# A four-stage language-model tower on one core: position and score matmuls as pairs of 64-row tiles, ranks by one comparison a tile

## The chip, the core and the metric

The kernel runs on one core of a Trainium2 chip. The metric is the device time of one execution in microseconds; the lower, the better. The core has a matmul engine (TensorE, PE in the profile), VectorE (DVE), ScalarE (ACT), GpSimd (POOL), and SyncE (SP), which here issues most transfers.

## The reference

Sixteen sequences of 512 tokens, model width 256, all in float32. A sequence passes three blocks, each added to its input:

- token block: `hashed = (prev * 263 + ids) % 262144`, a row of 128 from the table, times `proj_w`, gives `h` (512 x 256).
- position block, on the layer norm of `h`: `avg = cumsum(x) / (1..512)`; for each of 16 heads of 16 channels `pc = avg @ W_pe + b_pe` gives 31 values and 31 gates; `energy = stt + sigmoid(gate) * dyn`; softmax over the 31 taps; a causal convolution of `avg` with these 31 taps per token and head; `@ W_fc.T + residual`, layer norm, gamma and beta.
- a block on a selection, on the layer norm of the result: `scores = x @ w_router`, the 128 best tokens (of equal scores the earlier), attention over these with 16 heads of 16 and a causal mask, a gated MLP (width 682), the result put back in their rows.

```python
att = jnp.einsum('bqhd,bkhd->bhqk', q, k) / math.sqrt(HD)
att = jnp.where(mask, -jnp.inf, att)
att = jax.nn.softmax(att, axis=-1)
```

## The kernel before, in words

Everything of a sequence is held as four tiles of 128 tokens (index j). The kernel is a pipeline of four stages over sequences. In step t, sequence t is embedded, normed and averaged (s0), sequence t-1 does position energies, softmax and convolution (s1), t-2 selection and attention scores (s2), t-3 the rest of attention, MLP and output (s3). Each engine has its own hand-written order of calls for a step (`step`), in which a call may stand one step later than on another engine; semaphores bind them. `schedule` writes steps 0 to 4 out, runs steps 5 to 14 as a loop of five passes of two steps, and writes 15 to 18 out.

PSUM is eight banks: `xb` (two), used in turn by `embt`, `project`, `running` (the cumulative sum), `avg_by_token` and `position`; `tb` (two) for the transposed taps (`band_t`); `cb` for the convolution (`convolve`, column tiles of 32) and `w_fc`; `bb` (three) for everything of the selected tokens, from `pick_rows` to `put_back`, where `pick_rows` of the next sequence waits until the last rows of this one are added (`finish`).

What the change touches:

- `position(s, n)` (L1308 to L1320), eight calls a sequence: token tile n // 2, heads of half n % 2. `avg_t` holds channels on partitions; one f32 matmul over 128 rows with `pe_w`, which is zero outside a head's own 16 rows, gives 8 heads x 62 = 496 columns; a bf16 matmul of three rows adds the bias. Bank n % 2 of `xb`. `tanh(s, n)` (ScalarE, L662) takes the 248 gate columns, `product(s, n)` (VectorE, L913) multiplies into `en`.
- then `add_stt` (GpSimd), `tap_max` (VectorE), `sub_max` (GpSimd), `exp` (ScalarE), `tap_sum` (VectorE), `normalise` (GpSimd) per token tile; `send_band` writes the taps to DRAM and `load_rows` reads them back skewed.
- `mask_keys(s, g)` (GpSimd, L545) and `attend(s, g)` (TensorE, L1404), four calls a sequence: the keys of 128 channels are copied four times, each copy zero outside one head, and one f32 matmul over 128 rows gives the scores of four heads; a bf16 matmul adds the causal mask. Banks `bb[g % 2]`. `att_max`, `att_exp`, `att_rec`, `norm_att`, `att_t` follow, group by group.
- `count_above(s, p, j)` (L995): the rank of each token among 512 by up to three comparisons (greater, greater or equal for earlier tiles, equal under a mask in its own), summed in `select`.
- `variance` (L865), `norm1` (L884), `rms1b` (L1043), with the epsilon, source of `xln` and source of `hn`.

On the path from `w_out` to the MLP lie `xat_out`, `rms2`, the GpSimd power `rms`, `rms2b`, `turn(s, 1)`, `h2t`, `up`. In VectorE's order `centre`, `join` and `stats3` of s1 stand between `att_max` and the products of s0.

Of the kernel before, what the change touches and what calls it, by code (L numbers as in the profile page):

```python
# [16 lines left out]
def lm_tower_kernel(  # L17
# [31 lines left out]
    P = 128  # L49
# [7 lines left out]
    HH = H // 2  # L57
    BL = 32
# [24 lines left out]
    with ctx:  # L83
# [13 lines left out]
        eq_mask = sb("eq_mask", [P, P])  # L97
        inv = sb("inv", [P, L])
        iota = sb("iota", [P, P])
        head_mask = sb("head_mask", [P, 8])  # L100
        part = sb("part", [P, 4])
        causal = sb("causal", [P, 4, P], bf16)
        proj = sb("proj", [P, D])
        pe_w = sb("pe_w", [P, 2, HH, K])
        pe_row = sb("pe_row", [P, 2 * K])
        bias_row = sb("bias_row", [3, 2 * K])
        bias_part = sb("bias_part", [3, 3, 2 * K])
        bias_bf = sb("bias_bf", [3, 2, 2 * K], bf16)
        bias3 = sb("bias3", [3, 2, HH, K], bf16)
        ones3 = sb("ones3", [3, P], bf16)  # L110
# [21 lines left out]
        mv1 = sb("mv1", [P, NT, 2])  # L132
# [19 lines left out]
        mv2 = sb("mv2", [P, NT, 2])  # L152
# [3 lines left out]
        mv3 = sb("mv3", [P, NT, 2])  # L156
# [9 lines left out]
        junk_eq = sb("junk_eq", [P, P])  # L166
# [4 lines left out]
        counts = sb("counts", [P, NT, 3])  # L171
# [11 lines left out]
        k_m = sb("k_m", [P, 2, 8, P])  # L183
# [27 lines left out]
        pset = sem("pset")  # L211
        setup_done = sem("setup_done")
# [49 lines left out]
        cnt_r = sem("cnt_r")  # L262
# [52 lines left out]

        def settle(eng):

            eng.nop(nofuse=True)
# [9 lines left out]
        def _(sp):  # L328
# [18 lines left out]
            load(w_front, bias_row[:], bass.AP(b_pe.tensor, 0, [[0, 3], [1, 2 * K]]))  # L347
            load(w_front, stt_b[:], bcast(stt, H * K))
# [23 lines left out]
            sp.wait_ge(pset, 6)  # L372
# [51 lines left out]
            def load_scores(s):  # L424
                sp.wait_ge(sc_out, 16 * s + 16)
                settle(sp)
                if some(11 * s):
                    sp.wait_ge(cnt_r, 11 * s)
# [9 lines left out]
            def step(t, p, on):  # L438

                s0, s1, s2, s3 = t, t - 1, t - 2, t - 3  # L440
                if on[2]:
                    send_band(s2, 3)
                    load_rows(s2, 1)
                if on[1]:
                    send_avg(s1)
                    load_windows(s1)
                if on[2]:
                    send_scores(s2)
                    load_scores(s2)
                if on[1]:  # L450
                    send_band(s1, 0)
                    send_band(s1, 1)
                    load_rows(s1, 0)
                if on[3]:
                    store(s3, 0)
                    store(s3, 1)
                if on[1]:
                    send_band(s1, 2)
# [6 lines left out]
        def _(gp):  # L465
# [29 lines left out]
            def add_stt(s, j):  # L495
                gp.wait_ge(prod_r, 8 * s + 2 * j + 2)
# [48 lines left out]
            def mask_keys(s, g):  # L545

                a, m = g // 2, 4 * (g % 2)
                if g == 0:
# [1103 lines left out]
```

## Time and profile before

| | us |
|---|---|
| median of 3 runs | 1098.18 (1094.17 to 1099.13) |
| profiled execution | 1092.59 |
| its span, first to last instruction | 1090.8 |
| TensorE matmuls busy | 898.6 |
| VectorE busy | 738.7 |
| GpSimd busy | 559.2 |
| ScalarE busy | 445.7 |
| mean granted clock of TensorE | 0.945 |

Durations below come from the profiled execution. "Busy" is the union of an engine's instructions. An f32 matmul shows as two records. A granted clock of 1.00 is 2.4 GHz, 0.50 is 1.2 GHz. A line number is that of the source; copies of ScalarE all carry the line of their helper, L634.

### The profile page before, as it was taken

The numbers are of one execution on the slowest core, as the hardware profiler recorded it, in microseconds if no ns is written. First come the engines' busy times: TensorE is split into PE (matmuls) and PEld (weight loads), VectorE is DVE, ScalarE is ACT, GpSimd is POOL, SyncE is SP. The second block draws the span as 40 slices with busy tenths as digits, with TensorE's granted clock in tenths as the row PEclk, the third lists the DMA queues.
The fourth block names the chain that finished last, engine by engine and source line by source line (L and its number), as shares of the span: only waits on it lengthen the run. The fifth ranks groups of instructions, "written<-read, shape, count | busy, mean of one in ns | idle before, by whom it ended". The sixth has DMA issues, their size and how long they took to land.

```text
span 1090.8 us, 25222 instructions
## 1 busy us (share of the span) xinstructions
PE 898.6 (82%) x8498; PEld 625.9 (57%) x8529; DVE 738.7 (68%) x2228; ACT 445.7 (41%) x1314; POOL 559.2 (51%) x538
## 2 busy tenths in 40 slices
PE   1867889898988879898888888888798889897656
PEld 1352647575665647566574656657475656656535
DVE  5437577877758667786677776686777868684531
ACT  1232454535344443535245352434435453534231
POOL 3544655557364644646465554646455564544230
PEclk9677899999999989999899998999899999999797
DMA  5454436343524535352353534254363425244000
GB/s 190 100 145 107 117 76 177 69 148 84 143 74 110 139 65 164 79 143 79 95 136 84 167 70 127 69 136 117 71 174 69 146 69 146 79 126 117 10 20 20
DMA packets 88080, 116.10 MB, mean 106 GB/s; under 512 B 7398, under 2 KB 67600, under 8 KB 87952
## 3 DMA queue, kind: packets, MB, share of 16 engines
q1 hardware_dynamic: 85904, 110.22, 38.0%
q0 software_dynamic: 2048, 4.20, 1.5%
q8 instruction: 78, 1.28, 0.5%
q14 instruction: 50, 0.41, 0.1%
HBM read 63.47 MB, written 50.92 MB: 105 GB/s over the span
## 4 chain that ended last, share of the span: by engine, by line
issue 27%; PE 23%; POOL 18%; DMA 15%; DVE 11%; SPq 3%; ACT 2%; another core or an unknown queue 1%; POOLq 0%; DVEq 0%; ACTq 0%
DMA rows<-band_scratch 8%; DMA band_scratch<-taps 6%; POOL en L497 5%; POOL taps L512 5%; POOL en L504 4%; PE cb L1345 3%; PE tb L1329 3%; PE bb L1462 3%; PE xb L1295 3%; PE cb L1354 3%; PE xb L1317 3%; SPq L413 2%; POOL at L558 2%; PE bb L1414 2%; DVE v L940 1%
## 5 line engine op out<-in xcount | busy, mean ns | idle before, releaser
L1317 PE MATMUL xb<-pe_w,avg_t 128*128 128x496 f32 x256 | 146.3, 655 | 19.4 <-ACT avg_n L634 12.4
L497 POOL TENSOR_TENSOR en<-en,stt_b 128x496 f32<-128x496 f32 x64 | 79.1, 1235 | 141.2 <-DVE en L918 140.9
L1462 PE MATMUL bb<-h_t,w 128*128 128x128 f32 x768 | 108.5, 300 | 22.6 <-issue 13.7
L558 POOL TENSOR_TENSOR at<-at,arec 128x512 f32<-128x512 f32 x64 | 68.7, 1074 | 106.6 <-DVE arec L1057 106.6
L1462 PEld LDWEIGHTS bb<-h_t,w 128*128 128x128 f32 x768 | 99.8, 210 | 33.6 <-issue 22.7
L1052 DVE TENSOR_REDUCE amax<-bb 128x4 f32<-128x512 f32 x64 | 44.0, 687 | 108.2 <-remote 103.3
L731 ACT ACTIVATE at<-bb,amax 128x128 f32<-128x128 f32 x256 | 90.7, 372 | 44.9 <-DVE amax L1052 44.4
L666 ACT ACTIVATE th<-xb 128x248 f32<-128x248 f32 x128 | 48.6, 380 | 147.5 <-PE xb L1319 147.5
L1329 PE MATMUL tb<-eye,rows 128*128 128x128 f32 x512 | 70.7, 282 | 31.5 <-DMA rows<-band_scratch 26.1
L512 POOL TENSOR_TENSOR taps<-en,recs 128x496 f32<-128x496 f32 x64 | 65.4, 1022 | 46.4 <-DVE recs L932 46.4
L504 POOL TENSOR_TENSOR en<-en,mx 128x496 f32<-128x496 f32 x64 | 65.2, 1019 | 46.8 <-DVE mx L926 46.2
L634 ACT ACTIVATE cols<-tb 128x512 f32<-128x512 f32 x128 | 71.4, 596 | 41.1 <-PE tb L1329 40.0
L1329 PEld LDWEIGHTS tb<-eye,rows 128*128 128x128 f32 x512 | 56.8, 143 | 47.9 <-DMA rows<-band_scratch 27.0
L918 DVE SCALAR_TENSOR_TENSOR en<-th,xb 128x248 f32<-128x248 f32 x128 | 51.3, 401 | 45.2 <-ACT th L666 32.7
L1345 PEld LDWEIGHTS cb<-cols,win 128*32 128x32 f32 x4096 | 70.6, 160 | 18.1 <-issue 13.0
L1345 PE MATMUL cb<-cols,win 128*32 128x32 f32 x4096 | 77.6, 229 | 3.8 <-DVE v L940 2.6
L552 POOL TENSOR_TENSOR k_m<-k_t,head_mask 128x512 f32<-128x512 f32 x64 | 66.4, 1050 | 27.8 <-ACT k_t L634 27.8
L475 POOL DMA_INDIRECT emb<-in_embed,idx_now x64 | 62.2, 972 | 22.2 <-issue 17.1
L1319 PEld LDWEIGHTS xb<-bias,ones 3*128 3x128 bf16 x128 | 11.7, 91 | 102.7 <-issue 102.7
L1414 PE MATMUL bb<-k_m,q_t 128*128 128x512 f32 x128 | 69.3, 623 | 0.1
L1354 PE MATMUL cb<-fc,conv_t 128*128 128x256 f32 x256 | 66.3, 381 | 3.1 <-ACT conv_t L634 1.5
L1317 PEld LDWEIGHTS xb<-pe_w,avg_t 128*128 128x128 f32 x256 | 43.3, 202 | 40.0 <-ACT avg_n L634 16.3
(148 smaller groups left out, 1973.9 us busy)
## 6 DMA issues: line engine op xcount, KB each, us to landing
band_scratch<-taps SPq DMA_DIRECT2D x64, 512.5 KB, 3.9
rows<-band_scratch SPq DMA_DIRECT2D x128, 256.0 KB, 4.5
win<-avg_scratch SPq DMA_DIRECT2D x32, 512.0 KB, 6.5
avg_scratch<-avg_n SPq DMA_DIRECT2D x32, 256.0 KB, 2.5
out<-base SPq DMA_DIRECT2D x32, 256.0 KB, 3.3
sc_row<-score_scratch SPq DMA_DIRECT2D x16, 256.0 KB, 3.6
w<-in_w_t SPq DMA_DIRECT2D x2, 682.0 KB
emb<-in_embed,idx_now POOLq DMA_INDIRECT x64
```

The source lines that it names most:

```text
L497: G.tensor_tensor(en[:, j, :], en[:, j, :], stt_b[:], ALU.add).then_inc(sttadd_r, 1)
L504: G.tensor_tensor(by_head(en[:, j, :]), by_head(en[:, j, :]), mx[:, j, :].unsqueeze(2).to_broadcast([P, H, K]), ALU.subtract)\
L512: G.tensor_tensor(taps[:, j, 0:ROW].rearrange("p (h k) -> p h k", k=WIN)[:, :, 0:K], by_head(en[:, j, :]), recs[:, j, :].unsqueeze(2).to_b ...
L558: G.tensor_tensor(at[:, g % 2, :, :], at[:, g % 2, :, :], arec[:, 4 * g:4 * g + 4].unsqueeze(2).to_broadcast([P, 4, P]), ALU.mult)\
L634: A.activation(dst, src, ACT.Copy if not kw else ACT.Identity, **kw).then_inc(name, 1)
L731: A.activation(at[:, g % 2, c, :], bb[g % 2][:, c * P:(c + 1) * P], ACT.Exp, bias=amax[:, 4 * g + c:4 * g + c + 1], accum_out=asum[:, 4 * ...
L1317: T.matmul(dst, avg_t[:, a, j * P:(j + 1) * P], pe_w[:].rearrange("p a h k -> p (a h k)"), start=True, stop=False)
L1329: m = T.transpose(tb[b][:, c * P:(c + 1) * P], rows[:, j, (4 * b + c) * P:(4 * b + c + 1) * P], eye[:])
L1345: m = T.matmul(cb[32 * c:32 * c + 32, 0, a * P + q * BL:a * P + (q + 1) * BL], win_rows[:, j * QB + q, :, g], cols[:, j % 2, g, q * BL:(q ...
L1354: m = T.matmul(cb[:, 1, :], conv_t[:, j % 2, a, :], fc[:, a, :], start=(a == 0), stop=(a == 1))
L1414: T.matmul(dst, q_t[:, g // 2, :], k_m[:, g // 2, 4 * (g % 2):4 * (g % 2) + 4, :] .rearrange("p a b -> p (a b)"), start=True, stop=False)
L1462: m = T.matmul(bb[w][:, c * P:(c + 1) * P], (w1, w2)[w][:, k, f * P:(f + 1) * P], h_t[:, k, :], start=(k == 0), stop=(k == 1))
```

## The change

`position` and `attend` no longer contract over 128 rows. The 128 channels are halved: rows 0 to 63 (four heads) and rows 64 to 127 (four heads) are two tiles of the array, placed by `tile_position`, and write two banks. For `position`, one call a token tile covers both channel halves a = 0, 1; `xb[:, r]` then holds 8 heads, values in columns 0 to 247 and gates in 248 to 495. Both banks are filled by one call, so there is one buffer; one tanh and one product, over both banks, serve a token tile. The bias is set first, by a matmul of 64 rows a tile, of which three are ones. `stt_b`, `bias3`, `pe_w`, the column order of `cols` follow the new order of heads. For `attend`, one call gives eight heads; `k_m` keeps four copies a channel half, masked by `mask4` (one head of each half). The mask is added first, before the keys are waited for. A rank is one subtraction and comparison against `over`, which is 0 or minus the smallest normal float, with the sum as the rank. `xln` and `hn` are computed from PSUM, and the epsilon comes from a third column of `mv`.

Every engine's order of calls is written anew, and the place at which a step begins moves: TensorE's step now begins with `convolve(s2, 3)`, behind `running`; VectorE's with `norm3`, behind `tap_max(s0, 1)`.

```diff
+        def pos_of(kind):
+            return xb[:, :, kind * 2 * HC * K:(kind + 1) * 2 * HC * K]
...
-            def tanh(s, n):
-                act.wait_ge(pc_ps, 8 * s + n + 1)
-                if some(8 * s + n - 1):
-                    act.wait_ge(prod_r, 8 * s + n - 1)
-                A.activation(th[:, n % 2, :], xb[:, n % 2, HH * K:2 * HH * K], ACT.Tanh, scale=0.5)\
+            def tanh(s, j):
+                act.wait_ge(pc_ps, 4 * s + j + 1)
+                A.activation(th[:], pos_of(1), ACT.Tanh, scale=0.5).then_inc(tanh_r, 1)
...
-                V.tensor_scalar(var_t[:], mv_t[:, :, 1], eps, None, ALU.add).then_inc(var_r[i], 1)
+                V.tensor_reduce(var_t[:], mv_t[:, :, 1:3], AX, ALU.add).then_inc(var_r[i], 1)
...
-                    V.tensor_scalar(xln[p][:, j, :], h[p][:, j, :], mv1[:, j, 0:1], rstd1[:, j:j + 1],
+                    V.tensor_scalar(xln[p][:, j, :], xb[:, b, (j % 2) * D:(j % 2 + 1) * D], mv1[:, j, 0:1], rstd1[:, j:j + 1],
...
+            def product(s, j):
+                dve.wait_ge(tanh_r, 4 * s + j + 1)
+                if some(4 * s - 3 + j):
+                    dve.wait_ge(taps_r, 4 * s - 3 + j)
+                V.scalar_tensor_tensor(en[:, j, :].rearrange("p (r x) -> p r x", r=2), th[:],
+                                       1.0, pos_of(0), ALU.add, ALU.mult).then_inc(prod_r, 1)
...
+                V.scalar_tensor_tensor(junk[:], sc_row[:], sc[p][:, j:j + 1], over[:, L - (j + 1) * P:2 * L - (j + 1) * P],
+                                       ALU.subtract, ALU.is_gt, accum_out=rank[:, j:j + 1]).then_inc(rank_r, 1)
...
-                V.tensor_scalar(hn[:], xs[:], rr[:, 0:1], None, ALU.mult).then_inc(hn_r, 1)
+                V.tensor_scalar(hn[:], bb[0][:, 0:D], rr[:, 0:1], None, ALU.mult).then_inc(hn_r, 1)
...
+            def position(s, j):
+                if j == 0:
+                    pe.wait_ge(avgn_sb, 4 * s + 4)
                 else:
+                    pe.wait_ge(prod_r, 4 * s + j)
+                for r in range(2):
+                    T.matmul(xb[:, r, 0:4 * HC * K], ones3[64 * r:64 * r + 64, :],
+                             bias3[64 * r:64 * r + 64].rearrange("p i h k -> p (i h k)"),
+                             start=True, stop=False, tile_position=(64 * r, 0))
+                for a in range(2):
+                    for r in range(2):
+                        m = T.matmul(xb[:, r, 0:4 * HC * K].rearrange("p (i a x) -> p i a x", i=2, a=2)[:, :, a, :],
+                                     avg_t[64 * r:64 * r + 64, a, j * P:(j + 1) * P],
+                                     pe_w[64 * r:64 * r + 64].rearrange("p i u k -> p i (u k)"),
+                                     start=False, stop=(a == 1), tile_position=(64 * r, 0))
+                m.then_inc(pc_ps, 1)
...
+            def attend(s, a):
+                if a == 0:
+                    pe.wait_ge(q_r, s + 1)
                     pe.wait_ge(k_r, s + 1)
+                else:
+                    pe.wait_ge(aexp_r, 16 * s + 8)
+                for r in range(2):
+                    T.matmul(bb[r][:], eye_b[:], causal[:].rearrange("p a b -> p (a b)"), start=True, stop=False)
+                pe.wait_ge(km_r, 2 * s + a + 1)
+                for r in range(2):
+                    T.matmul(bb[r][:], q_t[64 * r:64 * r + 64, a, :],
+                             k_m[64 * r:64 * r + 64, a, :, :].rearrange("p u k -> p (u k)"),
+                             start=False, stop=True, tile_position=(64 * r, 0)).then_inc(att_ps, 1)
```

TensorE's order of a step afterwards (A, B, C, D are s0 to s3): convolve(C,3), att_t(D,0), w_fc(C,3), avg_by_token(B), attend(D,1), att_t(D,1), position(B,0), position(B,1), att_t(D,2), position(B,2), att_t(D,3), values(D), w_out(D), position(B,3), turn(D,1), up(D,0,0), score_t(C), embt(A), up(D,0,1), up(D,1,0), up(D,1,1), down(D,0), down(D,1), put_back(D), project(A), band_t(B,0), pick_rows(C), pick_t_rows(C), convolve(B,0), band_t(B,1), turn(C,0), w_fc(B,0), qk(C), convolve(B,1), band_t(B,2), attend(C,0), w_fc(B,1), values_in(C), convolve(B,2), band_t(B,3), w_fc(B,2), running(A).

VectorE's, from the attention scores of a step (C) to the turn for the MLP in the next: var2, att_max(C,2), att_max(C,3), centre(B,0), centre(B,1), join(B,0), att_rec(C,2), product(A,0), join(B,1), stats3(B,0), att_rec(C,3), product(A,1), stats3(B,1), var3, tap_max(A,0), product(A,2), tap_max(A,1), end of the step; norm3 twice, rms2, tap_sum 0, product 3, rms2b.

## Rows read from the trace of the kernel before

**Rows 1.** The page, part 1: busy time, share of the span and instructions.

```profile
PE 898.6 (82%) x8498; PEld 625.9 (57%) x8529; DVE 738.7 (68%) x2228; ACT 445.7 (41%) x1314; POOL 559.2 (51%) x538
```

**Rows 2.** Busy time by stretch, bounds from the starts of `embt` on TensorE.

```profile
core 0: us, PE busy (x) PEld busy (x) DVE busy (x) ACT busy (x) POOL busy (x), PEclk, DMA share, GB/s
0.00:108.65 108.65, 64.23 (x426) 34.22 (x427) 56.85 (x179) 24.66 (x51) 47.13 (x50) 0.78 0.49 136
19.34:108.65 89.31, 63.90 (x425) 34.01 (x426) 44.55 (x142) 23.17 (x49) 37.66 (x36) 0.74 0.50 138
108.65:921.22 812.57, 707.11 (x6904) 497.85 (x6931) 592.66 (x1784) 359.94 (x1066) 450.81 (x430) 0.97 0.42 111
481.22:546.95 65.73, 55.91 (x532) 39.33 (x533) 45.62 (x138) 27.65 (x82) 34.62 (x34) 0.95 0.41 107
546.95:607.15 60.20, 53.23 (x532) 37.42 (x533) 45.69 (x138) 27.64 (x82) 34.62 (x34) 1.00 0.43 114
921.22:1090.80 169.58, 127.22 (x1170) 93.86 (x1173) 89.17 (x267) 61.13 (x197) 61.25 (x60) 0.91 0.25 68
```

**Rows 3.** Instructions in order of time on TensorE, two position tiles.

```profile
start us, us, engine line op out<-in xcount [idle before <-releaser]
579.68 1.10 PE L1317 MATMUL xb<-pe_w,avg_t 128*128 128x496 f32 x2 [0.80 <-ACT avg_n L634]
581.02 1.10 PE L1317 MATMUL xb<-pe_w,avg_t 128*128 128x496 f32 x2
582.05 0.38 PE L1319 MATMUL xb<-bias,ones 3*128 3x496 bf16 x1
```

**Rows 4.** The same on TensorE, an attention group and what follows it.

```profile
574.02 1.13 PE L1414 MATMUL bb<-k_m,q_t 128*128 128x512 f32 x2
575.20 1.03 PE L1354 MATMUL cb<-fc,conv_t 128*128 128x256 f32 x4
```

**Rows 5.** The same, tiled and plain matmuls.

```profile
558.19 2.05 PE L1392 MATMUL bb<-h_t,qkv_w 128*128 128x128 f32 x16
...
569.14 1.21 PE L1345 MATMUL cb<-cols,win 128*32 128x32 f32 x64
570.28 1.09 PE L1329 MATMUL tb<-eye,rows 128*128 128x128 f32 x8
...
586.45 1.40 PE L1437 MATMUL bb<-at_t,v_p 128*32 128x128 f32 x32
```

**Rows 6.** Groups by line: busy us, mean ns of one, idle before.

```profile
L918 DVE SCALAR_TENSOR_TENSOR en<-th,xb 128x248 f32<-128x248 f32 x128 | 51.3, 401 | 45.2 <-ACT th L666 32.7 <-issue 10.6
L892 DVE TENSOR_SCALAR xln<-h,mv,rstd 128x256 f32<-128x256 f32 x64 | 46.6, 788 | 1.3 <-POOL rstd L487 1.3
L1052 DVE TENSOR_REDUCE amax<-bb 128x4 f32<-128x512 f32 x64 | 44.0, 687 | 108.2 <-remote 103.3 <-PE bb L1416 4.9
L951 DVE SCALAR_TENSOR_TENSOR v<-v,mv,gamma_b 128x256 f32<-128x256 f32 x64 | 39.4, 657 | 0.0
L1005 DVE TENSOR_SCALAR_CACHE_REDUCE junk<-sc_row,sc 128x512 f32<-128x512 f32 (+1 forms) x64 | 34.5, 539 | 0.0
L960 DVE SCALAR_TENSOR_TENSOR v<-v,rstd,h 128x256 f32<-128x256 f32 x64 | 28.0, 478 | 1.1 <-POOL rstd L521 0.5
L940 DVE TENSOR_TENSOR v<-cb,xln 128x256 f32<-128x256 f32 x64 | 26.9, 421 | 35.0 <-PE cb L1354 33.7
L1076 DVE SCALAR_TENSOR_TENSOR gs<-th,bb 128x384 f32<-128x384 f32 x32 | 17.7, 554 | 20.6 <-ACT th L760 20.6
```

**Rows 7.** TensorE in order of time: from `w_out` to the MLP, quiet step.

```profile
588.35 1.13 PE L1445 MATMUL bb<-wo,o_t 128*128 128x256 f32 x4 [0.50 <-ACT o_t L634]
...
592.09 0.44 PE L1382 MATMUL bb<-eye,hn 128*128 128x128 f32 x2
593.24 1.60 PE L1462 MATMUL bb<-h_t,w 128*128 128x128 f32 x12 [0.71 <-ACT h_t L634]
```

**Rows 8.** The same place at the loop's jump, and a stretch behind it.

```profile
526.39 0.44 PE L1382 MATMUL bb<-eye,hn 128*128 128x128 f32 x2
530.16 2.90 PE L1462 MATMUL bb<-h_t,w 128*128 128x128 f32 x12 [3.33 <-issue]
...
530.10:532.00 1.90, 1.84 (x8) 1.87 (x9) 1.57 (x4) 0.00 (x0) 1.25 (x2) 0.50 0.05 13
```

**Rows 9.** TensorE in order of time: waits for rows from DRAM.

```profile
501.10 1.09 PE L1329 MATMUL tb<-eye,rows 128*128 128x128 f32 x8 [1.33 <-DMA rows<-band_scratch]
...
566.34 1.09 PE L1329 MATMUL tb<-eye,rows 128*128 128x128 f32 x8 [0.77 <-DMA rows<-band_scratch]
```

More of the change, by code:

```diff
@@ L623, in _ @@
             gather(0)
+            G.memset(over[:], 0.0).then_inc(oset, 1)
+            gp.wait_ge(oset, 1)
+            G.affine_select(out=over[:], in_=over[:], compare_op=ALU.is_ge, fill=-FLOAT_MIN, base=P - L,
+                            pattern=[[1, 2 * L - P]], channel_multiplier=-1).then_inc(oset, 1)
             gp.wait_ge(scr_zero, 32)
@@ L1101, in step @@
                 p0, p1, p2, p3 = p, 1 - p, p, 1 - p
+                if on[2]:
+                    norm3(s2, p2, 0)
+                    norm3(s2, p2, 1)
+                if on[3]:
+                    rms2(s3)
                 if on[1]:
+                    tap_sum(s1, 0)
                     product(s1, 3)
-                    tap_sum(s1, 0)
-                    product(s1, 4)
-                    tap_max(s1, 1)
-                    product(s1, 5)
+                if on[3]:
+                    rms2b(s3)
+                if on[2]:
+                    score(s2, p2, 0)
+                    score(s2, p2, 1)
+                if on[1]:
+                    tap_sum(s1, 1)
                 if on[3]:
@@ L1110, in step @@
                 if on[1]:
-                    tap_sum(s1, 1)
-                    product(s1, 6)
                     tap_max(s1, 2)
@@ L1169, in step @@
                     var2_of(s1)
-                    centre(s1, 0)
                 if on[2]:
+                    att_max(s2, 2)
                     att_max(s2, 3)
                 if on[1]:
+                    centre(s1, 0)
+                    centre(s1, 1)
                     join(s1, p1, 0)
@@ L1486, in step @@
                 p0, p1, p2, p3 = p, 1 - p, p, 1 - p
+                if on[2]:
+                    convolve(s2, 3)
                 if on[3]:
+                    att_t(s3, 0)
+                if on[2]:
+                    w_fc(s2, 3)
+                if on[1]:
+                    avg_by_token(s1)
+                if on[3]:
+                    attend(s3, 1)
+                    att_t(s3, 1)
+                if on[1]:
+                    position(s1, 0)
+                    position(s1, 1)
+                if on[3]:
+                    att_t(s3, 2)
+                if on[1]:
+                    position(s1, 2)
+                if on[3]:
+                    att_t(s3, 3)
+                    values(s3)
+                    w_out(s3)
+                if on[1]:
+                    position(s1, 3)
+                if on[3]:
+                    turn(s3, 1)
                     up(s3, 0, 0)
@@ L1501, in step @@
                     down(s3, 1)
[L1502 to L1504 removed]
                     put_back(s3)
                 if on[0]:
[L1507 removed]
                     project(s0)
+                if on[1]:
+                    band_t(s1, 0)
                 if on[2]:
@@ L1529, in step @@
                 if on[2]:
-                    attend(s2, 1)
-                if on[1]:
-                    band_t(s1, 2)
-                if on[0]:
-                    running(s0, p0)
+                    values_in(s2)
                 if on[1]:
@@ L1538, in step @@
                     w_fc(s1, 2)
[L1539 to L1564 removed]
+                if on[0]:
+                    running(s0, p0)
             pe.wait_ge(ids_in, 96)
```

367 lines of the change are left out of this document (137 added, 230 removed).

## The prediction

> **What bounds the kernel now.** I read the page first, for the shares of the engines [rows 1], then the busy time by stretch, to see how the span divides [rows 2], then TensorE's instructions in order of time through one step, with the releasers of its gaps [rows 3 to 5], then the groups by line for the costs of one instruction [rows 6], and last the places where TensorE stands still [rows 7 to 9].
>
> The program is a pipeline of 19 steps, one sequence entering at each of the first 16. From the first transposes of the third sequence (108.65) to those of the last (921.22) there are 13 steps in 812.57 us, 62.5 each [rows 2]. A quiet step takes 60.20 us, of which TensorE is busy 53.23, VectorE 45.69, GpSimd 34.62 [rows 2]. So TensorE bounds the step nearly alone, and the 7.0 us it idles are many gaps of a microsecond or less. Four of the thirteen steps hold the jump back of the loop and take about 65.7 [rows 2]: TensorE waits 3.33 us for nothing but its own and VectorE's instructions, and then runs at half rate, the granted clock 0.50, that is 1.2 instead of 2.4 GHz [rows 8]. The fill (108.65 us) and the drain (169.58) are chains of latency with the clock at 0.74 and 0.91 [rows 2].
>
> **TensorE's work, part by part.** An old position tile costs from one start to the next 581.02 - 579.68 = 1.34 us, of which 582.05 - 581.02 = 1.03 are its two f32 records and 0.31 the bias; eight a step are 10.7 us [rows 3]. An attend group costs 575.20 - 574.02 = 1.18; four are 4.7 [rows 4]. New: a position tile of the change does the work of two old ones with two bias matmuls side by side (0.31 where they overlap) and two pairs of matmuls of half the columns (248). Where the two row tiles of a pair run together a pair costs half of 1.03, the two pairs 1.03. I take 1.3 a tile, 5.2 a step; saved 5.5. An attend call of the change has two mask matmuls (0.31 each, by the bias) and one pair of the old length (1.18 - 0.31 = 0.87): 1.5, two of them 3.0; saved 1.7. Together 7.2 us: TensorE's work goes from 53.2 to about 46.0 a step.
>
> No row shows row tiles. The nearest are the column tiles: 32 records of 128 columns in four column groups took 1.40 us, where 16 plain ones took 2.05, so 44 ns a record against 128 [rows 5]: tiles do overlap, in f32 too, by a factor near 3 out of 4. The bounds are therefore full overlap (7.2 saved) and none (the same columns one after the other: 0 saved); I take the first, to which the factor of the column tiles is nearer.
>
> The change also puts six to eight switches between whole-array and tiled matmuls into a step. The 64 records of a convolution start at 569.14 and the transposes behind them at 570.28, 1.14 for a group that lasts 1.21 by its own row [rows 5]: a switch costs less than 0.1 us, at most 0.8 a step, and I take zero. The Trainium skill, page "TensorEngine Tiling (Array Packing)", section "Key Properties", says that changing the tiling mode drains the engine; by it each switch would expose the tail of a matmul, some 0.15 us by these rows, 1 us a step, and the step would come out that much longer. The rows speak against it, and it is inside my range.
>
> **The other engines.** Products: 248 elements take 401 ns and 384 take 554, so 496 take some 0.68 us; four instead of eight save 0.5 us a step of VectorE [rows 6]. xln read from PSUM should cost what L940 does with a PSUM operand, 0.42, instead of 0.79: 1.5 us. The four rank comparisons replace eleven of 0.34 to 0.74 (the longest group is 539 on average): about 2 us. With the variance and hn, VectorE drops from 45.7 to 40, GpSimd by the two key masks to 32.5. None of them bounds a step (they have 14 and 25 us to spare), so these savings count only where they stand in a chain, and I give them nothing by themselves. The setup gains a 128 x 896 mask and one load: at most 2 us, mostly beside the loads, and I take 1.
>
> **What the new order lets through.** The position matmuls had two buffers of xb; now both banks are one tile, so matmul, tanh and product follow each other: 1.3 + 0.2 + 0.6 + 0.03 + 0.7 + 0.06 = 2.9 us a tile, with TensorE free for 1.6 of it. I followed one step from the end of attend(1), at 0. VectorE: two att_max until 1.5 (0.69 each), centre four times (0.66 on average) until 4.0, join 0 (twice 0.48) until 4.9, then product 0 until 5.6 [rows 6]. TensorE meanwhile does att_t(1) and position 0, until 2.35, and then stands before position 1 until 5.65: **a gap of 3.3 us**. att_t(2), and 1.0 more of waiting before position 2 (8.55). att_t(3), values, w_out until 13.4 (0.7 of waiting for the copies), position 3 until 14.7. From w_out to the turn behind it there are 592.09 - 588.35 - 1.0 = 2.7 us in the old step, filled by two position tiles, and 1.15 from the turn to the MLP [rows 7]. In the new order VectorE has tap_sum 0 and product 3 ahead of hn, so the turn comes at 17.2 and the MLP at 18.4: **a gap of 2.5 and one of 0.8**. Then the MLP, put_back, project, band, pick, qk stand dense, 31.1 us of work, with about 0.95 before put_back (count and add_up), 0.4 and 1.5 for rows from DRAM (as the 1.33 and 0.77 us that this transfer costs before L1329 in the old steps) [rows 9], and then 5.0 us more of work to the end of attend(1): 18.4 + 31.1 + 2.9 + 5.0 = 57.4. So of the 7.2 us saved some 4.4 turn into waiting, because this part of the step is now a chain of latency, and a quiet step falls from 60.2 to about **57.4**. The 31.1 and the 5.0 are the old busy time of those calls, with attend at its new price.
>
> **The sum.** 13 steps x 2.8 = 36 us. The four crossings: the jumps of TensorE and of VectorE now lie at different places (after running, and after tap_max 1), so they might cost once each; one costs 5.1 with its slow clock (65.7 - 60.2 rounded down) [rows 2, 8]; I leave them at the old price and put 0 to 5 each more into the range. Fill and drain: TensorE has 7.2 less to do in each of some four more steps, 29 in all; they are chains, and I take a third, 10, off, and add 1 for the setup. 1090.8 - 36 - 10 + 1 = 1045.8 of span, 1047.6 with the 1.8 around it (the profiled execution took 1092.59). The median of the runs, 1098.18, is 5.6 over that execution: **1053**.
>
> **Rivals.**
> A. *The clock falls in every step.* The old crossing shows that 3.33 us without a matmul, or nearly, is followed by half rate: L1462's twelve records take 2.90 us instead of 1.60 [rows 7, 8]. The new order makes a gap of 3.3 before position 1 and one of 3.3 with a turn in it before the MLP, in each step. Nothing in the rows shows half rate after the 1.1 us gaps of old. One such slow stretch cost 5.1 less the 2.6 of its wait, 2.5 us; one to two a step cost 2.5 to 5, the step comes to 60 to 62, and the kernel to 1090 to 1118, some 1108, slower. It decides from 2.8 us a step upwards. The Trainium skill, page "TensorE: Matmul & The Clock Gate", Part 1, says that the throttled state is the default and activity lifts it; by that the gaps would bring this rival. Against it: 0.5 us less of contention for VectorE closes much of either gap.
> B. *The row tiles don't overlap.* Then nothing of the 7.2 us is saved; the position tiles grow by 1.3 each inside the chain, a little hides in its waits, and the step is 61 to 63: 1100 to 1125. The column tiles [rows 5] speak against it.
> C. *TensorE stays the bound with the gaps of old.* My chain rests on VectorE's slow durations beside GpSimd; if product 0 and hn come when the matmuls need them, the step is 46 + 7 = 53: 13 x 7.2 = 94 off, and 10 to 15 in fill and drain: 990 to 1000.
>
> **Chances.** My forecast (1025 to 1083) 0.40; C, with whatever lies between (under 1025), 0.27; A 0.23; B 0.05; anything else 0.05. Half a per cent (1093 to 1104) is about what a measurement of this kernel can tell from no change: A and B give 0.08 inside it and 0.22 over it, so faster is 0.70. The range goes from C's near side, 992, to A's far one, 1108; the forecast's own is 1025 to 1083.
>
> **What would show it.** TensorE's busy time in a quiet step near 46 with row tiles, near 52 without; the two L1317 pairs of a tile starting within tens of nanoseconds of one another; gaps before position 1 released by product 0, and before the turn by hn; a granted clock of 1.00 in the steps between crossings (A: under 0.95 in each); 16 starts of embt 57 us apart; crossings 5 us longer than that. I am wrong if the dense part holds gaps over 2 us (rows from DRAM, or pick waiting for the ranks), or if VectorE's centre and join run at 0.43 each and the first gap shrinks under 2.

## The result, and the profile after

| kernel | median us | range | runs | ratio to before, 95% |
|---|---|---|---|---|
| before | 1096.24 | 1094.17 to 1099.13 | 4 | 1 |
| after | 1138.55 | 1135.77 to 1140.63 | 4 | 1.0388 [1.0355, 1.0421] |

The change made the kernel 3.9% slower; the prediction was 1053 us, about 4% faster, and its range ended at 1108. The profiled execution has a span of 1135.8 us and a mean granted TensorE clock of 0.851, against 0.945 before.

First the page after, busy time by engine and the clock by slice (to be laid beside [rows 1]):

```profile
PE 856.5 (75%) x8754; PEld 670.4 (59%) x8785; DVE 663.7 (58%) x1926; ACT 440.9 (39%) x1250; POOL 533.9 (47%) x510
...
PEclk9667889898897988889788989888888897979687
```

The clock by slice before, from its page:

```profile
PEclk9677899999999989999899998999899999999797
```

VectorE has 75 us less to do, as intended. TensorE has only 42 us less. Of the 29 slices in the middle, the fifth to the thirty-third, 24 show a clock of 9 tenths before and 8 after. Then the busy time by stretch, columns as in [rows 2]: the 13 middle steps, a step without TensorE's jump in the loop, the next step, which holds one, and the drain:

```profile
110.14:953.66 843.52, 672.64 (x7056) 528.47 (x7082) 525.69 (x1529) 356.16 (x1012) 428.56 (x405) 0.87 0.42 106
562.74:627.93 65.19, 52.53 (x548) 41.42 (x550) 40.59 (x118) 27.61 (x78) 33.07 (x32) 0.87 0.42 106
627.93:692.53 64.60, 50.97 (x549) 40.55 (x551) 40.60 (x118) 27.49 (x78) 32.81 (x32) 0.90 0.43 107
...
953.66:1135.80 182.14, 134.90 (x1242) 105.69 (x1246) 86.23 (x244) 61.74 (x196) 59.27 (x57) 0.84 0.27 69
```

A middle step takes 843.52 / 13 = 64.9 us, where 62.5 stood before and 59.7 was forecast. The four steps with a jump (a wait of 1.46 to 1.98 us behind `running`, put down to "issue") take 64.6 to 68.9, the nine others 61.6 to 65.7, 63.9 on average. Of the 90 us between the forecast span (1045.8) and the measured one, 67 lie in these 13 steps; the other 23 lie in fill and drain, forecast at 269 together and measured at 110.1 + 182.1 = 292.

TensorE in order of time through one step, the idle time before a group and its releaser in brackets:

```profile
605.14 1.13 PE L1404 MATMUL bb<-k_m,q_t 64*128 64x512 f32 x4
606.20 0.66 PE L1416 MATMUL bb<-eye,at 128*128 128x128 f32 x4
606.79 0.38 PE L1300 MATMUL xb<-bias,ones 64*128 64x496 bf16 x2
607.01 1.00 PE L1305 MATMUL xb<-pe_w,avg_t 64*128 64x248 f32 x8
...
610.66 0.38 PE L1300 MATMUL xb<-bias,ones 64*128 64x496 bf16 x2 [2.65 <-DVE en L921]
610.88 1.00 PE L1305 MATMUL xb<-pe_w,avg_t 64*128 64x248 f32 x8
...
613.15 1.09 PE L1416 MATMUL bb<-eye,at 128*128 128x128 f32 x4 [1.27 <-ACT at_t L646]
...
614.56 1.86 PE L1305 MATMUL xb<-pe_w,avg_t 64*128 64x248 f32 x8
...
624.14 0.44 PE L1371 MATMUL bb<-eye,hn 128*128 128x128 f32 x2 [2.20 <-DVE hn L1059]
625.30 2.63 PE L1451 MATMUL bb<-h_t,w 128*128 128x128 f32 x12 [0.71 <-ACT h_t L646]
...
636.38 1.99 PE L1467 MATMUL bb<-delta,pick_t 128*128 128x256 f32 x8 [0.68 <-DVE delta L1080]
...
653.52 1.97 PE L1318 MATMUL tb<-eye,rows 128*128 128x128 f32 x8 [3.24 <-DMA rows<-band_scratch]
```

There are three gaps of over 2 us: before position 1, before the turn, and before the third band transposes. The third is 2.6 to 4.4 us long in the last twelve of the 13 steps, the other two are alike in all. The same records run at two speeds: a position tile's eight take 1.00 us at 607.01 and at 610.88 and 1.86 at 614.56, the MLP's twelve 2.63 where [rows 7] have 1.60, the transposes 1.97 where [rows 9] have 1.09. Windows of the same step show the clock in the last but one column:

```profile
606.00:610.60 4.60, 2.01 (x16) 1.20 (x14) 4.30 (x11) 3.87 (x19) 2.68 (x3) 1.00 0.42 115
610.60:612.00 1.40, 1.22 (x10) 0.78 (x10) 1.40 (x3) 0.07 (x1) 1.40 (x2) 1.00 0.12 37
612.00:618.80 6.80, 5.65 (x46) 3.97 (x50) 5.51 (x17) 2.78 (x5) 4.75 (x5) 0.50 0.81 147
...
643.00:649.80 6.80, 6.80 (x149) 6.07 (x149) 3.78 (x15) 3.71 (x9) 5.10 (x5) 1.00 0.50 119
653.00:656.30 3.30, 2.57 (x11) 1.89 (x12) 0.00 (x0) 1.19 (x2) 0.00 (x0) 0.50 0.00 0
```

Through the first gap and through position 1 behind it the clock is 1.00 (2.4 GHz). From 612.00 on it is 0.50 (1.2 GHz): before this fall TensorE idled 2.65 us, worked for 1.2, and idled another 1.27. The clock is full again in the dense part, and 0.50 again behind the third gap. This comes about three times a step. The time at half rate follows from the mean clock: (1 - 0.851) x 2 x 1135.8 = 338 us, against (1 - 0.945) x 2 x 1090.8 = 120 before. The Trainium skill, page "TensorE: Matmul & The Clock Gate", Part 1, says that the throttled state is the default and that activity lifts it; the trace agrees in kind: 1.00 in the dense stretch at 643.00, 0.50 at 653.00 behind the third gap.

The first gap on VectorE, in order of time:

```profile
607.51 1.66 DVE L954 SCALAR_TENSOR_TENSOR v<-v,mv,gamma_b 128x256 f32<-128x256 f32 x4
609.09 0.87 DVE L963 SCALAR_TENSOR_TENSOR v<-v,rstd,h 128x256 f32<-128x256 f32 x2
609.97 0.64 DVE L921 SCALAR_TENSOR_TENSOR en<-th,xb 128x496 f32<-128x496 f32 x1
```

Position 0 ends at 608.01, and its product stands behind the centring (four instructions, 1.66 us) and a join (two, 0.87) until 609.97; TensorE's next tile starts at 610.66. The third gap on SyncE's queue:

```profile
638.58 1.19 SPq L441 DMA_DIRECT2D out<-base  x2
640.01 0.35 SPq L393 DMA_DIRECT2D band_scratch<-taps  x1
...
646.15 1.90 SPq L419 DMA_DIRECT2D rows<-band_scratch  x4
```

The taps of tile 3 are normalised by 637.27 + 1.38 = 638.65, but their transfer is issued behind the two output stores, at 640.01. The rows are read back from 646.15 on, and TensorE can go on at 653.52. SyncE's order had the stores ahead of this transfer in the kernel before, too, where it did no harm: in the step shown they were issued 3 us before the taps were sent.

```profile
548.34 1.16 SPq L435 DMA_DIRECT2D out<-base  x2
552.59 3.05 SPq L387 DMA_DIRECT2D band_scratch<-taps  x2
```

### The profile page after: what moved, and what is told of

It reads as the page before. It is cut to its first block, busy times and chain, and to the rows that moved or that the text cites. A ratio compares the mean times of both kernels' runs of the same rounds, so it can differ in the third digit from the quotient of the medians.

```text
span 1135.8 us, 24808 instructions
## 1 busy us (share of the span) xinstructions
PE 856.5 (75%) x8754; PEld 670.4 (59%) x8785; DVE 663.7 (58%) x1926; ACT 440.9 (39%) x1250; POOL 533.9 (47%) x510
## 4 chain that ended last, share of the span: by engine, by line
PE 50%; DMA 16%; DVE 15%; issue 10%; ACT 4%; SPq 3%; POOL 2%; DVEq 0%; POOLq 0%; ACTq 0%
PE bb L1451 10%; DMA band_scratch<-taps 8%; DMA rows<-band_scratch 8%; PE xb L1305 5%; PE cb L1343 5%; PE tb L1318 4%; PE bb L1404 4%; PE cb L1334 3%; PE bb L1416 3%; PE xb L1280 3%; PE bb L1467 3%; SPq L419 2%; DVE amax L1042 2%; DVE sums L933 2%; PE xb L1300 2%
## 5 line engine op out<-in xcount | busy, mean ns | idle before, releaser
L1451 PE MATMUL bb<-h_t,w 128*128 128x128 f32 x768 | 121.2, 329 | 11.4 <-ACT h_t L646 11.4
L1451 PEld LDWEIGHTS bb<-h_t,w 128*128 128x128 f32 x768 | 116.5, 242 | 16.3 <-ACT h_t L646 16.2
L549 POOL TENSOR_TENSOR rr<-ms,half_neg 128x1 f32<-128x1 f32 x32 | 17.6, 551 | 193.1 <-DVE ms L1025 193.1
L519 POOL TENSOR_TENSOR taps<-en,recs 128x496 f32<-128x496 f32 x64 | 78.0, 1219 | 45.1 <-DVE recs L935 45.0
L1305 PE MATMUL xb<-pe_w,avg_t 64*128 64x248 f32 x512 | 89.2, 483 | 0.0
L511 POOL TENSOR_TENSOR en<-en,mx 128x496 f32<-128x496 f32 x64 | 65.2, 1020 | 48.9 <-DVE mx L929 48.9
L1416 PE MATMUL bb<-eye,at 128*128 128x128 f32 x256 | 56.0, 358 | 30.3 <-ACT at_t L646 22.2
L1416 PEld LDWEIGHTS bb<-eye,at 128*128 128x128 f32 x256 | 36.2, 178 | 62.3 <-issue 41.8
L676 ACT ACTIVATE th<-xb 128x496 f32<-128x496 f32 x64 | 37.5, 586 | 82.8 <-PE xb L1305 82.8
L1305 PEld LDWEIGHTS xb<-pe_w,avg_t 64*128 64x128 f32 x512 | 64.5, 248 | 8.1
L1300 PE MATMUL xb<-bias,ones 64*128 64x496 bf16 x128 | 29.6, 460 | 48.9 <-DVE en L921 45.5
```

The lines of the kernel that those rows point to most:

```text
L519: G.tensor_tensor(taps[:, j, 0:ROW].rearrange("p (h k) -> p h k", k=WIN)[:, :, 0:K], by_head(en[:, j, :]), recs[:, j, :].unsqueeze(2).to_b ...
L1305: m = T.matmul(xb[:, r, 0:4 * HC * K].rearrange("p (i a x) -> p i a x", i=2, a=2)[:, :, a, :], avg_t[64 * r:64 * r + 64, a, j * P:(j + 1) ...
L1416: m = T.transpose(bb[2][:, c * P:(c + 1) * P], at[:, g % 2, c, :], eye[:])
L1451: m = T.matmul(bb[w][:, c * P:(c + 1) * P], (w1, w2)[w][:, k, f * P:(f + 1) * P], h_t[:, k, :], start=(k == 0), stop=(k == 1))
```

## Experiments

My theory after the trace: the work shrank as forecast, and the gaps cost twice, once as idle time and once as half rate behind them. Rivals: the row tiles themselves are dear (they don't overlap, or switching costs time); or the loss is plain latency, whatever the clock.

Where an experiment moves calls, the names are those of the order of a step. "Clock" is the profiled execution's mean.

**Do the row tiles overlap (e4)?** Both matmuls of a pair get rows 0 to 63. The upper half of the channels is left out of positions and scores.

```diff
-    avg_t[64 * r:64 * r + 64, a, j * P:(j + 1) * P], ... tile_position=(64 * r, 0))
+    avg_t[0:64, a, j * P:(j + 1) * P],               ... tile_position=(0, 0))
```

> The changed kernel in which the second tile of each pair in position and attend reads rows 0 to 63, too, so that both tiles of a pair use the same rows of the array; sizes, banks and orders are the same, the upper half of the channels is left out of the computation. It measures what the overlap of the two row tiles is worth. Theory overlap: the span of one position tile on TensorE grows from 1.2 to 2.3 us and that of an attend pair from 1.06 to 1.9, some 6 us of work a step, and with the position chain longer by 1.1 a tile the kernel takes 1190 to 1230 us. Rival (the tiles never overlapped): the same spans as now and 1138 us.

Measured: 1275.67 us, 1.1648 [1.1573, 1.1723], clock 0.832. The eight records, at a full clock, in the trace of e4:

```profile
610.53 0.59 PE L1300 MATMUL xb<-bias,ones 64*128 64x496 bf16 x2
610.96 1.83 PE L1305 MATMUL xb<-pe_w,avg_t 64*128 64x248 f32 x8
```

1.83 against 1.00 us: two row tiles run side by side almost wholly, and the theory that they don't overlap falls (rival B). The kernel lost more than the 1190 to 1230 us that were expected; behind the gaps, at half rate, the same eight records take 3.51 us (at 615.07).

**What the small parts do in the old order (e3).** Before, with the rank comparison, xln and hn from PSUM and the variance by one reduction.

```diff
-                V.tensor_scalar(hn[:], xs[:], rr[:, 0:1], None, ALU.mult)
+                V.tensor_scalar(hn[:], bb[0][:, 0:D], rr[:, 0:1], None, ALU.mult)
```

> The kernel before with the small VectorE parts of the change alone: one comparison a rank tile, xln and hn from PSUM, the epsilon by a reduction; position, attend and every order as before. VectorE does 4 to 5 us less a step. Theory (these parts lie beside TensorE and count only in the chains through hn and xln): 0 to 1.5 us a step, 1075 to 1096 us. Rival (they carry a loss, since the matmuls of running now wait for all four xln tiles): 1096 to 1110.

Measured: 1100.39, 1.0027 [0.9995, 1.0060], clock 0.947. No gain, as the prediction had it ("nothing by themselves"), and above the 1075 to 1096 expected here. `running` now waits for all four tiles of xln; whether that took back a small gain stays open.

**Is it the clock (e1)?** After, with seven dead matmuls a step (nothing reads their result) in the three gaps: two before position 1, two before the turn, three before the third band transposes. They write a bank that is overwritten next.

```diff
+            def fill(n):
+                for _ in range(n):
+                    T.matmul(tb[0][:], tri[:], inv[:], start=True, stop=True)
...
+                    fill(2)
                     position(s1, 1)
```

> The changed kernel with seven extra f32 matmuls of 512 columns a step on TensorE, into a bank that nobody reads at that time: two before position 1, two before the turn for the MLP, three before the third band transposes. They stand in the three longest gaps of the changed kernel (2.65, 2.20 and 3.2 to 4.4 us) and feed nothing. Theory clock (the falls to half rate behind these gaps cost most of the loss): the granted clock rises from 0.851 to over 0.95, a step of some 64.6 us falls to 58 to 60, and the kernel from 1138 to 1060 to 1085 us. Rival waits (the chain of waits alone sets the step, half rate falls in time that is waited anyway): the clock rises, the time stays at 1130 or above, or grows by the 6 us a step of added work where it doesn't fit.

Measured: 1079.66, 0.9849 [0.9788, 0.9910], clock 0.956, steps without a jump 58.8 to 60.8. Time and clock lie where the theory had them. Adding 7 us of useless work to every step took 5% off the time of after. This is the strongest single reading: the dead matmuls release nothing, so if the waits alone set the step, they could not have shortened it.

**Can the order close the gaps (e2, e6, e5)?** e2 makes three moves: product 0 behind the first centre and product 1 ahead of the second join; rms2b ahead of product 3; the last taps ahead of the stores. e6 makes only the first, e5 only the last, which is this:

```diff
                     send_band(s1, 2)
+                    send_band(s1, 3)
                 if on[3]:
                     store(s3, 0)
                     store(s3, 1)
                 if on[1]:
-                    send_band(s1, 3)
                     load_rows(s1, 1)
```

> The changed kernel with three calls moved and nothing else: VectorE's product 0 stands behind the first centre instead of behind both centres and join 0 (and product 1 ahead of join 1 and stats3); hn for the MLP stands ahead of product 3; SyncE sends the last band tile ahead of the two stores. Theory order (the gaps come from what is queued ahead of the releasers): the gap before position 1 falls from 2.65 to about 1.2 us, the one before the turn from 2.20 to 1.5, the one before the third band transposes from 3.2 to 4.4 to under 1.5; with the clock then held the step falls by 4 to 7 us and the kernel to 1040 to 1080. Rival: the waits only move on to the next call, and the kernel stays at 1115 to 1140.

> The changed kernel with VectorE's calls around the products moved alone: product 0 behind the first centre, product 1 ahead of join 1 and stats3. Theory: the gap before position 1 falls from 2.65 to 1.86 us (as in the kernel with all three calls moved), and since the next wait is that for position 1's own tanh and product, the kernel gains 0.5 to 1.5 us a step and stands at 1115 to 1132. Rival (this gap carries the loss): under 1110.

> The changed kernel with one call moved: SyncE sends the last band tile (send_band 3) ahead of the two stores of the output. In the changed kernel the normalise that releases it ends about 1.4 us before its issue, and the transfer then takes 6.1 us beside the two stores. Theory queue (the third gap is made by these stores): the gap before the third band transposes falls from 3.2 to 4.4 us to under 1.5, one slow-clock stretch a step goes with it, and the kernel falls by 2.5 to 4 us a step to 1085 to 1105. Rival (the tap chain of this tile is late by itself): the gap stays over 2.5 and the kernel over 1125.

| kernel | median us | ratio to before | clock |
|---|---|---|---|
| e2, all three | 1107.09 | 1.0100 [1.0035, 1.0166] | 0.869 |
| e6, product | 1124.12 | 1.0305 [1.0253, 1.0356] | 0.882 |
| e5, queue | 1093.17 | 1.0024 [0.9994, 1.0055] | 0.879 |

The move of one DMA alone takes the change from 3.9% slower to level with before, as expected (1085 to 1105 us). All three together are worth no more: e2 was expected at 1040 to 1080 and came to 1107, a little above e5, though the two intervals touch. e6 came out as expected (1115 to 1132). SyncE's queue in e5, and the transposes that wait for it:

```profile
672.71 0.37 SPq L393 DMA_DIRECT2D band_scratch<-taps  x1
673.41 1.08 SPq L441 DMA_DIRECT2D out<-base  x2
679.39 1.90 SPq L419 DMA_DIRECT2D rows<-band_scratch  x4
```

```profile
686.92 1.09 PE L1318 MATMUL tb<-eye,rows 128*128 128x128 f32 x8 [2.30 <-DMA rows<-band_scratch]
```

The gap shrinks from 2.6 to 4.4 us to between 1.1 and 2.3, and the eight transposes behind it take 1.09 again, not 1.97 (1.47 in one step). Two falls of the clock a step are left of three. A step without a jump (537.96 to 598.37) takes 60.41 us, TensorE busy 50.61: against the 65.19 of after 2.9 us less idle and 1.9 less busy. In e6 the first gap shrinks from 2.65 to 1.85, but 2.2 to 3.6 stand before the turn and still 2.6 to 3.4 before the band transposes.

**Order and filling together (e8, e11, e12, e14).** e8 is e2 with five dead matmuls; e11 is e5 with five (2 before position 1, 2 before the turn, 1 before the band); e14 is e5 with seven (one more before att_t 2, one more before the band); e12 is e5 with the product moved, and no filling.

The filling of e11:

```diff
+                    fill(2)
                     position(s1, 1)
...
+                    fill(2)
                     turn(s3, 1)
...
                     convolve(s1, 1)
+                    fill(1)
                     band_t(s1, 2)
```

> The changed kernel with the three moves of calls and, in the waits that remain, f32 matmuls of 512 columns that feed nothing: one before position 1, one before att_t 2, two before the turn for the MLP, one before the third band transposes. Theory clock: with both the quiet step falls to 55 to 57 us at a clock over 0.95, and the kernel to 1020 to 1055. Rival (the moves and the fill cure the same loss, so they don't add): 1070 to 1085, as with the fill alone.

> The changed kernel with send_band 3 ahead of the stores and with f32 matmuls of 512 columns that feed nothing in the waits that remain: two before position 1 (a wait of 2.66 us), two before the turn for the MLP (2.20), one before the third band transposes (1.45 to 2.30); VectorE's order as in the change. Theory (the late rows and the clock are two causes, and VectorE's order is no third): the clock over 0.95, quiet steps of 56 to 58 us, 1035 to 1060 us. Rival (the order of VectorE is worth something too once the clock holds): no faster than the kernel with all three moves and fill, 1065 to 1080.

> The changed kernel with send_band 3 ahead of the stores and with product 0 and 1 earlier in VectorE's order; hn stays behind product 3. It separates the three moves, of which the one on the queue alone gave 45 us and all three together only 31. Theory (the earlier product brings position 1 and 2 forward but norm3, and with it nothing of the turn, so it is worth about nothing beside the queue): 1085 to 1100. Rival (the earlier product is the harmful one): over 1105, as with all three.

> As the kernel with the moved send_band 3 and fill, with one more matmul that feeds nothing before att_t 2 (a wait of 1.26 us) and two instead of one before the third band transposes. Theory: more of the clock's falls go, at most 1 us a step more, 1030 to 1060 us. Rival (fill that is as long as its wait starts to delay the matmuls behind it): 5 to 15 us slower than with less fill.

| kernel | median us | ratio to before | clock |
|---|---|---|---|
| e8, three moves, 5 dead | 1068.13 | 0.9777 [0.9739, 0.9814] | 0.947 |
| e11, queue, 5 dead | 1043.40 | 0.9534 [0.9509, 0.9560] | 0.959 |
| e14, queue, 7 dead | 1047.57 | 0.9577 [0.9552, 0.9603] | 0.961 |
| e12, queue and product | 1103.89 | 1.0092 [1.0061, 1.0124] | 0.867 |

e11 beats both kernels: 4.7% under before. e8 missed the 1020 to 1055 us that were expected of it; e12 fell between its theory (up to 1100) and its rival (from 1105). e11's windows (the 13 steps, then a step without a jump) and its gaps:

```profile
107.92:868.96 761.04, 661.75 (x7212) 495.40 (x7212) 530.12 (x1528) 355.89 (x1012) 427.31 (x403) 0.98 0.46 118
517.97:575.23 57.26, 50.73 (x562) 38.15 (x561) 40.97 (x119) 27.48 (x78) 32.88 (x31) 1.00 0.48 121
```

```profile
616.84 1.99 PE L1475 MATMUL tb<-inv,tri 128*128 128x512 f32 x4
...
619.57 0.38 PE L1300 MATMUL xb<-bias,ones 64*128 64x496 bf16 x2 [0.74 <-DVE en L921]
...
657.85 1.09 PE L1318 MATMUL tb<-eye,rows 128*128 128x128 f32 x8 [1.16 <-DMA rows<-band_scratch]
```

Two dead matmuls take 1.99 us, so five take 5.0, and the useful work of the step is 50.73 - 5.0 = 45.7. At a full clock the step is 57.3. Two more dead matmuls (e14) gave next to no more clock (0.961) and cost 4 us.

**Why moving the product hurts (e16), and hn (e15).** e16 is e11 with the product moved; e15 is e5 with rms2b, which makes hn, ahead of product 3; its edit:

```diff
                     tap_sum(s1, 0)
-                    product(s1, 3)
                 if on[3]:
                     rms2b(s3)
+                if on[1]:
+                    product(s1, 3)
```

> The changed kernel with send_band 3 ahead of the stores, product 0 and 1 earlier, and the fill of the best kernel so far (two before position 1, two before the turn, one before the third band transposes; 1043.4 us). Theory clock (the earlier product only made the clock fall at dearer places): with the clock held the move is worth 0 to 1 us a step, 1030 to 1045. Rival chain (the move delays something that the step waits for, join 0 and with it stats3, norm3 and the ranks): 1050 to 1065, as the 11 us without fill.

> The changed kernel with send_band 3 ahead of the stores and with hn for the MLP ahead of product 3. Theory (product 3 half a microsecond later delays add_stt, the tap chain and the rows of the last band tile; hn half a microsecond earlier shortens the gap before the turn by as much): nearly nothing, 1088 to 1100. Rival (this move is what spoiled the three together): over 1102.

Measured: e16 1075.61, 0.9797 [0.9723, 0.9871], clock 0.946. That is 2.6 points over e11 (0.9534) with nearly its clock, and above what the rival theory, a chain, had (1050 to 1065). Most of its steps without a jump take 59.3 to 59.5 us, and 1.0 to 1.7 us stand before the turn even behind the dead matmuls. The trace of e12 shows the chain, on GpSimd:

```profile
662.49 1.02 POOL L534 TENSOR_TENSOR rstd<-var,half_neg 128x4 f32<-128x4 f32 x1 [2.35 <-DVE var L877]
```

A product ahead of the second centre delays join 1, stats3 and the variance; GpSimd waits 2.35 us for it, and norm3 and hn come late. Counted from the start of avg_by_token, GpSimd's rstd starts after 12.1 us in e11 and after 14.4 in e12 and e16, and hn ends after 18.5 in e11 and after 20.3 in e16. The time gained before position 1 is paid back before the turn.

e15 took 1100.88, 1.0036 [0.9982, 1.0090], clock 0.879: no gain. The gap before the turn stays 2.20. VectorE and GpSimd there, in e15 and then in after:

```profile
667.30 1.02 POOL L511 TENSOR_TENSOR en<-en,mx 128x496 f32<-128x496 f32 x1
...
667.54 0.93 DVE L1059 TENSOR_SCALAR hn<-y,rr 128x256 f32<-128x256 f32 x1
```

```profile
622.92 1.02 POOL L511 TENSOR_TENSOR en<-en,mx 128x496 f32<-128x496 f32 x1
...
623.64 0.45 DVE L1059 TENSOR_SCALAR hn<-y,rr 128x256 f32<-128x256 f32 x1
```

In every middle step of both kernels hn ends 0.15 us behind the end of GpSimd's `sub_max` (668.47 and 668.32 here, 624.09 and 623.94 in after). Started earlier, it only takes longer.

**Which gap carries it (e17)?** e5 with dead matmuls only before the turn:

```diff
                 if on[3]:
+                    fill(2)
                     turn(s3, 1)
```

> The changed kernel with send_band 3 ahead of the stores and with two f32 matmuls that feed nothing before the turn for the MLP alone. Theory (the slow clock is dear where dense work follows, that is behind the turn, in front of the MLP, and cheap before position 1, where the step waits for other engines anyway): most of the 50 us between this kernel without fill (1093) and with all of it (1043) comes, 1050 to 1070. Rival (each gap costs alike): 1070 to 1085.

Measured: 1098.35 us, 0.9991 [0.9954, 1.0028], clock 0.893. Neither expectation held: filling only this gap is worth at most a per cent against e5. The trace shows why. The MLP behind the turn does run at a full clock, and then TensorE waits for rows at the first band transposes, 1.1 to 2.3 us a step, where e5 has 0 to 1.1:

```profile
542.73 4.18 PE L1451 MATMUL bb<-h_t,w 128*128 128x128 f32 x36
...
556.15 1.75 PE L1318 MATMUL tb<-eye,rows 128*128 128x128 f32 x8 [2.24 <-DMA rows<-band_scratch]
```

The half rate behind position 1 is still there, and with it the late hn. Counted as above, hn ends after 20.2 to 20.6 us in most steps of after, e5 and e17 (read from 430 to 760), and after 18.5 or 18.6 in e14, whose clock doesn't fall in the middle, and in the steps of e11 and e1 in which it holds. So the traces put some 2 us a step of the filling's gain on the gap before position 1; no run fills that gap alone.

**The attend tiles alone (e10).** Before, with only the score matmuls and the key masks in row tiles.

```diff
-                    attend(s2, 1)
...
-                    attend(s2, 2)
+                    attend(s2, 1)
...
-                    attend(s2, 3)
```

> The kernel before with the score matmuls alone in row tiles (two key masks and two attend calls a sequence instead of four, at the places of the old first and third); position, products, ranks and all else as before. Theory: TensorE's work falls by 1.7 us a step where it is the bound, and GpSimd's by 2.1, without a new wait: 1068 to 1085 us. Rival (any TensorE work taken out of this order turns into waiting or into a lower clock, as in the change): 1092 to 1105.

Measured: 1112.83, 1.0210 [1.0167, 1.0254], slower than both expectations. The profiled execution, the fastest of the four (1104.76), has a clock of 0.947; the other three have 0.931 to 0.940, where the thirteen of before beside them have 0.945 to 0.957. So part of this loss is the clock. In the 13 middle steps of the profiled execution TensorE is busy 690.7 us instead of 707.1, and they take 823.1 instead of 812.6: the work saved, and more, comes back as waits:

```profile
631.26 1.97 PE L1328 MATMUL tb<-eye,rows 128*128 128x128 f32 x8 [2.35 <-DMA rows<-band_scratch]
...
644.06 0.66 PE L1426 MATMUL bb<-eye,at 128*128 128x128 f32 x4 [0.92 <-POOL at L558]
```

The wait for rows is 2.1 to 2.6 in the steps around this one, where [rows 9] have 1.33 and 0.77, and the other steps of before up to 2.05, probably because less work stands ahead of the same transfer. Behind the one shown the transposes run at half rate. Since the edit also moves the scores of four heads to a later place in the order, the run doesn't tell the place from the work.

## Why the prediction was wrong, step by step

- **The work terms held.** Position tile: 1.3 forecast, 608.01 - 606.79 = 1.22 measured. Attend: 1.5 forecast, 606.20 - 604.83 = 1.37. Step of TensorE: 46.0 forecast, 45.7 in e11. VectorE: 40 forecast, 40.6. Product 0.68 against 0.65. Two parts of VectorE's sum were off and cancel: xln takes 0.53 us, not 0.42 (1.0 a step saved instead of 1.5), and the ranks save 3.1 a step instead of 2. The small parts were worth nothing (e3).
- **Switches at zero held.** From the whole-array transposes to the first row tile at 606.79 there is no idle time, and the tile costs less than its forecast, which had no switch in it. By the Trainium skill, page "TensorEngine Tiling (Array Packing)", section "Key Properties", a change of mode drains the engine; no such cost can be read here.
- **The first two gaps were placed right and sized a little high.** Before position 1: 3.3 forecast, 2.65 measured, released by the product. From the end of attend(1) position 1 starts after 4.39 us instead of 5.65, since VectorE's centre takes 0.42 each instead of 0.66, but position 0 ends after 1.74 instead of 2.35. The prediction named centre and join at 0.43 and a first gap under 2 as a sign of being wrong; the first half of it came, the second did not. Before the turn: 2.5 forecast, 2.20, released by hn. The rest: 0.71 and 0.68 before the MLP and put_back (0.8 and 0.95 forecast).
- **The failed step: "13 steps x 2.8 = 36 us", from a step of 57.4 in which gaps cost idle time alone, with "a granted clock of 1.00 in the steps between crossings".** The cost of a slow clock in every step was put at nothing in the sum; only rival A had it, with a chance of 0.23. The forecast step is 57.4 and e11's, at a clock of 1.00, 57.26, but in after the step without a jump at 562.74 takes 65.19. The difference of 7.8 divides by the windows: TensorE is busy 52.53 in place of 46.0, 6.5 more, and idle 12.7 in place of 11.4, 1.3 more. The first is the clock: the same work takes 45.7 at 1.00 in e11. e1 shows the direction of cause: filling the gaps, with more work, brings the clock back to 0.956 and takes 59 us off.
- **A mis-sized term: 1.5 for the wait for rows before band_t(B,2).** It measured 3.24, and 2.6 to 4.4 in the twelve steps that have it. The transfer was costed by its old wait, with the work ahead of it already 7 us shorter; and send_band(B,3) came to stand behind two stores that were no longer early. e5 prices this one term, with the clock that hangs on it: 1138.55 to 1093.17, or 1.0388 to 1.0024. The prediction named a gap over 2 us here as a sign of being wrong, and it was.
- **Rival A was right in kind and too small.** It had one to two slow stretches a step and 60 to 62 us; there are about three, and 64.9, and its 1108 became 1138.6. The third is that of the wait for rows. Against A the prediction held that faster VectorE instructions would close the gaps; they came out 0.65 and 0.3 us shorter, and the clock fell behind them all the same.
- **Crossings and ends.** The four steps with TensorE's jump take 67.2 on average, 3.3 over the nine others, where 5.1 was forecast; the others are slow too. Fill and drain were to lose 10 us and gained 14, nearly all in the drain (182.1 instead of 169.6), which runs at a clock of 0.84 instead of 0.91.
- **Rivals B and C fell**: B by e4, C since the gaps came where the chain of latency put them.

What of the loss belongs to which mechanism: filling alone (seven dead matmuls) recovers 5.4 points (after's 1.0388 in one set of runs to 0.9849 in another), the queue alone 3.6, the queue with five dead matmuls 8.5; they are nearly additive. So e11 comes to 1043 where 1053 was forecast, but that is another kernel, with a transfer moved and matmuls added, and does not bear the forecast out. Open stays how the rest of the filling's gain divides among the gaps, and why e5 and e17 spread over 1086 to 1098 and 1088 to 1102 in nine runs each, where the four of after and the four of e11 keep within 5 us.

## What to carry to other kernels

Where the bounding engine is TensorE, gaps of 2 to 4 us, as here, may have to be priced twice: as idle time, and as the work behind them at half rate, in every pass through the loop. The granted clock of the stretch behind a gap tells which. Before work is taken from such an engine, list for each transfer it covered what stands ahead of that transfer in its DMA queue; one issue moved ahead of two stores was worth 3.6% here. And when a faster kernel stops gaining, dead matmuls in all its gaps tell in one run whether the clock or the latency is the loss; in one gap alone they can show nothing (e17), since the time saved turns into the next wait.

## What the runs showed of the hardware that was not expected

- With 52 of 65 us busy in a step, TensorE still falls to 1.2 GHz some three times a step; the stretch at 612.00 to 618.80 is at 0.50 with TensorE busy for 5.65 of its 6.80 us, behind 2.65 us idle, 1.2 busy and 1.27 idle. The length of the longest wait alone doesn't tell: behind the 2.20 before the turn the MLP runs at half rate in after, and behind the 2.30 at 686.92 in e5 the transposes take their full-rate 1.09.
- Two row tiles of 64 rows in f32, to two PSUM banks, take 1.00 us for eight records where the same eight in one row group take 1.83: a factor of 1.83 out of 2.
- VectorE's hn, begun beside GpSimd's `sub_max`, ended 0.15 us behind it, whenever it began: it took 0.93 us in e15 and 0.45 in after, against 0.35 before, where no GpSimd instruction ran beside it.
